# Pole kernels: the shift and the squares move to ScalarE, the poles come in quarters

### What is the reference?

```python
    xs = x[:, :, ::2, ::2]
    alpha = jnp.fft.fft2(xs)
    lam1 = jnp.fft.fftfreq(Sy).astype(jnp.float32) / dty * two_pi * 1j
    lam2 = jnp.fft.fftfreq(Sx).astype(jnp.float32) / dtx * two_pi * 1j
    wp1 = wp1r + 1j * wp1i
    wp2 = wp2r + 1j * wp2i
    inv1 = 1.0 / (wp1[None, :, :, :] - lam1[:, None, None, None])
    inv2 = 1.0 / (wp2[None, :, :, :] - lam2[:, None, None, None])
    t1 = jnp.einsum('biox,oikp->bikpx', alpha, inv1)
    res1 = jnp.einsum('bikpx,xikq,ikpq->bkpq', t1, inv2, res)
```

### Which lines change?

ScalarE now makes the shifted imaginary part (`wd`) and the two squares (`sq`) for each chunk, two chunks ahead of its PSUM copies, and signals `squared`. `lam` is made with its sign reversed, so that it can be ScalarE's bias. VectorE starts a chunk with the sum of the squares. `wi` and `wr` come in quarters of 1024 poles, imaginary first, with one semaphore for each pair of quarters.

```diff
--- before.py
+++ after.py
@@ -971,13 +971,16 @@
     N = CH * KP
     with ExitStack() as local:
         wr, wi = (net.sb(local, k, [P, 2, N]) for k in ("wr", "wi"))
-        den, re, im = (net.sb(local, k, [P, 2, BANK]) for k in ("den", "re", "im"))
+        den, re, im, wd = (net.sb(local, k, [P, 2, BANK]) for k in ("den", "re", "im", "wd"))
+        sq = net.sb(local, "sq", [P, 2, 2, BANK])
         dft = net.sb(local, "dft", [P, 3, P])
         grid, lam = net.sb(local, "grid", [P, 2, 3]), net.sb(local, "lam", [P, 2])
         freq = net.sb(local, "freq", [P, 1])
         acc = net.ps(local, "acc", [P, 2, 2, BANK])
         consts, inverse, transformed, kept = (net.sem(local, k) for k in ("consts", "inverse", "transformed", "kept"))
-        poles = [net.sem(local, f"poles{n}") for n in range(2)]
+        shift_known, squared = net.sem(local, "shift_known"), net.sem(local, "squared")
+        PARTS = 4
+        poles = [net.sem(local, f"poles{p}") for p in range(2 * PARTS)]
         block = local.enter_context(nc.Block())
         CHUNKS = N // BANK
         PER = BANK // KP
@@ -990,8 +993,12 @@
 
                 sp.dma_start(grid[:, n, :], ins[name][:, 0:3].to_broadcast([P, 3])).then_inc(consts, 16)
             for n, name in enumerate(("wp1", "wp2")):
-                sp.dma_start(wr[:, n, :], ins[name + "r"].to_broadcast([P, N])).then_inc(poles[n], 16)
-                sp.dma_start(wi[:, n, :], ins[name + "i"].to_broadcast([P, N])).then_inc(poles[n], 16)
+                for q in range(PARTS):
+                    part = slice(N // PARTS * q, N // PARTS * q + N // PARTS)
+                    sp.dma_start(wi[:, n, part], ins[name + "i"][:, part].to_broadcast([P, N // PARTS])).then_inc(
+                        poles[PARTS * n + q], 16)
+                    sp.dma_start(wr[:, n, part], ins[name + "r"][:, part].to_broadcast([P, N // PARTS])).then_inc(
+                        poles[PARTS * n + q], 16)
 
         @block.vector
         def _(dve):
@@ -1001,25 +1008,20 @@
             v.drain()
             v.reciprocal(lam[:], lam[:])
             v.drain()
-            v.tensor_scalar(lam[:], lam[:], freq[:, 0:1], 2.0 * np.pi, ALU.mult, ALU.mult)
-            v.drain()
+            v.tensor_scalar(lam[:], lam[:], freq[:, 0:1], -2.0 * np.pi, ALU.mult, ALU.mult).then_inc(shift_known, 1)
             for n in range(2):
-                dve.wait_ge(poles[n], 32)
                 for k in range(CHUNKS):
-                    wr_k, wi_k = (tile_[:, n, BANK * k:BANK * k + BANK] for tile_ in (wr, wi))
+                    i = n * CHUNKS + k
+                    wr_k = wr[:, n, BANK * k:BANK * k + BANK]
                     den_k, re_k, im_k = (tile_[:, k % 2, :] for tile_ in (den, re, im))
-                    wait_past(dve, transformed, n * CHUNKS + k - 1)
-                    v.tensor_scalar(wi_k, wi_k, lam[:, n:n + 1], None, ALU.subtract)
-                    v.tensor_tensor(re_k, wr_k, wr_k, ALU.mult)
-                    v.drain()
-                    v.tensor_tensor(den_k, wi_k, wi_k, ALU.mult)
-                    v.drain()
-                    v.tensor_tensor(den_k, den_k, re_k, ALU.add)
+                    dve.wait_ge(squared, i + 1)
+                    wait_past(dve, transformed, i - 1)
+                    v.tensor_tensor(den_k, sq[:, k % 2, 0, :], sq[:, k % 2, 1, :], ALU.add)
                     v.drain()
                     v.reciprocal(den_k, den_k)
                     v.drain()
                     v.tensor_tensor(re_k, wr_k, den_k, ALU.mult)
-                    v.scalar_tensor_tensor(im_k, wi_k, -1.0, den_k, ALU.mult, ALU.mult).then_inc(inverse, 1)
+                    v.scalar_tensor_tensor(im_k, wd[:, k % 2, :], -1.0, den_k, ALU.mult, ALU.mult).then_inc(inverse, 1)
             v.drain()
 
         @block.tensor
@@ -1037,19 +1039,37 @@
         @block.scalar
         def _(act):
             a = nc.scalar
-            for n in range(2):
-                for k in range(CHUNKS):
-                    act.wait_ge(transformed, n * CHUNKS + k + 1)
-                    i = slice(PER * k, PER * k + PER)
-                    real, imag = (acc[:, k % 2, z, :].rearrange("p (i m) -> p i m", m=KP) for z in range(2))
-                    if n == 0:
-                        a.copy(g1[:, i, 0, :], real)
-                        a.copy(g1[:, i, 1, :], imag).then_inc(kept, 1)
-                    else:
-                        real, imag = (z.rearrange("p i (g m) -> p i g m", g=GROUP) for z in (real, imag))
-                        a.mul(g2[:, i, :, 0, :], imag, -1.0)
-                        a.copy(g2[:, i, :, 1, :], real)
-                        a.copy(g2[:, i, :, 2, :], imag).then_inc(kept, 1)
+
+            def square(i):
+                n, k = divmod(i, CHUNKS)
+                chunk = slice(BANK * k, BANK * k + BANK)
+                act.wait_ge(poles[PARTS * n + k * PARTS // CHUNKS], 32)
+                wait_past(act, inverse, i - 1)
+                a.activation(sq[:, k % 2, 1, :], wi[:, n, chunk], ACT.Square, bias=lam[:, n:n + 1])
+                a.activation(sq[:, k % 2, 0, :], wr[:, n, chunk], ACT.Square)
+                a.activation(wd[:, k % 2, :], wi[:, n, chunk], ACT.Identity, bias=lam[:, n:n + 1]).then_inc(squared, 1)
+
+            def keep(j):
+                n, k = divmod(j, CHUNKS)
+                act.wait_ge(transformed, j + 1)
+                i = slice(PER * k, PER * k + PER)
+                real, imag = (acc[:, k % 2, z, :].rearrange("p (i m) -> p i m", m=KP) for z in range(2))
+                if n == 0:
+                    a.copy(g1[:, i, 0, :], real)
+                    a.copy(g1[:, i, 1, :], imag).then_inc(kept, 1)
+                else:
+                    real, imag = (z.rearrange("p i (g m) -> p i g m", g=GROUP) for z in (real, imag))
+                    a.mul(g2[:, i, :, 0, :], imag, -1.0)
+                    a.copy(g2[:, i, :, 1, :], real)
+                    a.copy(g2[:, i, :, 2, :], imag).then_inc(kept, 1)
+            act.wait_ge(shift_known, 1)
+            square(0)
+            square(1)
+            for i in range(2, 2 * CHUNKS):
+                square(i)
+                keep(i - 2)
+            keep(2 * CHUNKS - 2)
+            keep(2 * CHUNKS - 1)
 
 
 def residues(net, source, scale_table, bias_table, g1, g2, coef):
```

### What did one profiled run look like?

How to read it: one execution, slowest core, us unless ns; L and a number is a source line. 1 busy time by engine, 2 the same in 40 slices (tenths; PEclk the granted TensorE clock), 3 DMA queues, 4 the chain that set the end, 5 groups by cost and what they waited for, 6 DMA issues and landing times. The chain is left out here.

```text
span 10977.4 us, 357918 instructions
## 1 busy us (share of the span) xinstructions
PE 8837.5 (81%) x158370; PEld 4448.7 (41%) x158370; DVE 9180.9 (84%) x10651; ACT 8401.7 (77%) x5579; POOL 0.2 (0%) x4
## 2 busy tenths in 40 slices
PE   0889879996665798688888888888888888888688
PEld 0344334333443686333333333333333333333355
DVE  6777756666777698799999999999999999998788
ACT  0555545554662543799999999999999999999698
POOL 0000000000000000000000000000000000000000
PEclk9999989998887999799999999999999999999899
DMA  7999879995673586555555555555555555555576
GB/s 286 249 258 256 237 217 264 263 263 211 273 276 108 169 279 234 94 107 109 112 109 106 107 108 108 112 108 106 109 107 108 111 110 108 106 106 98 154 216 194
DMA packets 1196580, 1826.06 MB, mean 166 GB/s; under 512 B 135201, under 2 KB 956449, under 8 KB 1124769
## 3 DMA queue, kind: packets, MB, share of 16 engines
q1 hardware_dynamic: 1195040, 1803.15, 65.0%
HBM read 717.88 MB, written 411.04 MB: 103 GB/s over the span
## 5 line engine op out<-in xcount | busy, mean ns | idle before, releaser
L1968 DVE SCALAR_TENSOR_TENSOR grown_ex<-ratio,ex 128x2048 f32<-128x2048 f32 x1024 | 2332.4, 2287 | 83.9 <-issue 33.3
L1846 ACT ACTIVATE ex<-ex 128x2048 f32<-128x2048 f32 x1024 | 1925.5, 1898 | 4.1
L2101 PE MATMUL out<-ex,kan_basis 32*32 32x512 f32 x32768 | 1427.5, 639 | 539.4 <-DVE z L1950 361.7
L2101 PE MATMUL out<-grown_ex,kan_basis 32*32 32x512 f32 x32768 | 1551.9, 629 | 55.3 <-DVE grown_ex L1968 42.8
L556 PE MATMUL conv<-uc,w 128*32 128x512 f32 x12288 | 1451.6, 598 | 17.2 <-DMA uc<-u 16.8
L1842 ACT ACTIVATE ex<-kin,offset 128x2048 f32<-128x2048 f32 x512 | 1013.3, 1991 | 48.2 <-PE out L2101 42.1
L463 ACT ACTIVATE v<-conv,cb 128x512 f32<-128x512 f32 x512 | 350.8, 685 | 907.2 <-PE conv L556 406.8
L2101 PEld LDWEIGHTS out<-grown_ex,kan_basis 32*32 32x32 f32 x32768 | 543.5, 106 | 657.6 <-issue 563.8
L2101 PEld LDWEIGHTS out<-ex,kan_basis 32*32 32x32 f32 x32768 | 395.1, 106 | 1001.2 <-issue 927.9
L556 PEld LDWEIGHTS conv<-uc,w 128*32 128x32 f32 x12288 | 495.7, 109 | 725.6 <-issue 674.5
L2240 DVE TENSOR_TENSOR d<-xt 128x2313 f32<-128x2313 f32 (+2 forms) x256 | 621.8, 2495 | 94.6 <-PE acc L2294 94.3
(11 more groups left out here) (282 smaller groups left out, 16020.4 us busy)
## 6 DMA issues: line engine op xcount, KB each, us to landing
uc<-u SPq DMA_DIRECT2D x2048, 129.0 KB, 3.5
xt<-in_x SPq DMA_DIRECT2D x128, 1024.0 KB, 7.4
t<-v SPq DMA_DIRECT2D x128, 1024.0 KB, 9.8
back_k<-ku SPq DMA_DIRECT2D x1024, 128.0 KB
xt<-in_x SPq DMA_DIRECT2D x32, 2048.0 KB, 7.6
xt<-t SPq DMA_DIRECT2D x64, 1024.0 KB, 6.8
tt<-t SPq DMA_DIRECT2D x64, 1024.0 KB, 12.0
x<-x SPq DMA_DIRECT2D x64, 1024.0 KB, 4.9
```

What stands on the lines that cost most here:

```text
L1846: a.activation(ex[:, j], ex[:, j], ACT.Exp, scale=-1.0).then_inc(exps, 1)
L1968: v.scalar_tensor_tensor(grown_ex[:, j % 2], ratio[:], LARGEST, ex[:, j], ALU.min, ALU.mult).then_inc(grown, 1)
L2101: last = m.matmul(out[rows(i), g, :], k["kan_basis"][rows(g), kind - 1, n, :], base[rows(g), cols(i)], start=(n == 0), stop=(n == BASES - ...
```

### How long did it take before?

| what | value |
|---|---|
| median of 3 runs | 10975.53 us (10970.5 to 10987.75) |
| the profiled execution | 10979.16 us |
| its span in the trace | 10977.4 us |
| granted TensorE clock over the span | 0.939 |
| busy: PE, DVE, ACT | 81%, 84%, 77% |
| first poles load issued | 3375.51 us |
| first and last reciprocal of the stage start | 3390.91 and 3501.15 us |
| next stage's first load issued | 3513.32 us |

### Faster or slower?

The kernel needs nearly the same time, 0.34% less.

The change made the kernel faster: 10942.9 us (median of 12 runs, 10928.31 to 10965.08) against 10981.33 us before (12 runs). The ratio is 0.9966, 95% interval 0.9958 to 0.9974, which is 29 to 46 us of 10981. The profiled execution spans 10936.5 us, 40.9 us less than the one of before.

A forecast was written before the change was run, and what follows sets the result against it. VectorE was taken to bound the stage; 28.8 us from fifteen shorter steps and 7.2 us from an earlier start made 36 us (0.33%) less, 10939.5 us, range 10928 to 10956.

The forecast's parts named there:

- the forecast for the stage: Stage of 16 chunks with no other work running: 36 us gained, all of it reaching the program's end.
- The fifteen steps: VectorE's chunk-to-chunk steps in the stage: each shorter by 1.92 us, 28.8 us in all.
- The step of VectorE's chunk: VectorE's time from one chunk to the next: 5.41 us instead of 7.33, read from the trace before.
- the way in which a slower kernel was feared: ScalarE's tile traffic doubles VectorE's operations in the stage: 45 us more, 11021 us; chance of slower 0.03.
- hold the high clock throughout: TensorE in the stage: about 1.7 us idle keeps its clock high, 3.7 us a chunk; otherwise 10961 us.
- the prediction's own estimate for a chunk at the low clock: TensorE's matmuls for one chunk, if held at the low clock: 6.8 us.
- The start: Before VectorE's first add in the stage: at about 3382.9 instead of 3390.14, 7.2 us gained.
- the first pair of quarters: First pole loads of the stage: landed near 3380.9, from 3375.5 plus 2.9 fixed plus 2.5 us.
- The three ScalarE operations: ScalarE's new work ahead of VectorE's first add: three operations at about 0.6 us each.
- ScalarE and TensorE as the next limit: Whether another engine takes over the stage: ScalarE about 3.5 us per 5.4, TensorE 3.7 at the high clock.

### Why was the prediction right, and where its terms were off?

The prediction said 10939.5 us, 36 us less; measured were 10942.9 and a ratio that stands for 37 us (29 to 46). The stage itself gained 34.3 us, and what follows it lasted the same in the two traces (7464.1 and 7463.7 us), so that the gain reached the end, as the prediction had it. That the whole program's figure comes so near the forecast is in part luck: single runs of either kernel spread over 25 to 37 us, and the forecast for the stage was 1.7 us too large.

**The main cause.** VectorE bounded the stage that makes the pole kernels, and the change took three of its seven operations per chunk onto ScalarE, which does them beside VectorE's reciprocal. VectorE's step from chunk to chunk fell from 7.33 to 5.40 us. The fifteen steps took 110.24 us before and 82.84 after: 27.4 us. With this part alone (poles still in whole 2 MB loads) the stage fell from 139.6 to 109.6 us and the ratio of the times was 0.9977 (0.9967 to 0.9986). With the whole change but each chunk's squares made only after VectorE had ended the chunk before, the step was 7.47 us, the stage 136.0 us and the ratio 1.0003 (0.9994 to 1.0013). With the quartered loads alone, VectorE doing everything, the step stayed at 7.32 us and the stage at 132.5. So the gain is the overlap, not the shorter list of instructions and not the earlier poles.

**The step of VectorE's chunk: right.** It was read as the stretch in the trace of before from the sum of squares to the end of the chunk, 5.41 us; measured 5.40. ScalarE's traffic did not stretch VectorE: the reciprocal took 3.353 us on average before and after. This settles the way in which a slower kernel was feared.

The two mean rows, before and after (line, engine, operation, shapes, count, busy us, mean ns, idle us):

```profile
L1019 DVE RECIPROCAL den<-den 128x512 f32<-128x512 f32 x16 | 53.7, 3353 | 1.2
```

```profile
L1021 DVE RECIPROCAL den<-den 128x512 f32<-128x512 f32 x16 | 53.6, 3353 | 1.2
```

The Trainium skill, "VectorE: DVE Perf Modes", section "First, the fixed hardware budget", says that a reciprocal is an iterated divide with a repeat count of 8. The trace agrees in kind: 3.353 us against 0.686 us for a sum of the same size.

**The fifteen steps: 28.8 us forecast, 27.4 measured.** The prediction had TensorE hold the high clock throughout, and this step failed for the first chunks. TensorE does hold it from the fourth chunk on (granted 1.00 from 3403 to 3460 us), with 1.7 us of idle time per chunk as forecast. But the first chunk comes after 17.6 us of idle time at a granted 0.50, the low one of the two levels. It takes 6.6 us against VectorE's 5.4 (the prediction's own estimate for a chunk at the low clock was 6.8). VectorE waited 1.54 us for it. It waited 0.17 us more after the third chunk, which was slow in part (granted 0.50 from 3398 to 3400 us): the prediction took it from one chunk of before that 2.2 us of idle time leave the clock high, and here it fell after 2.22. The two waits lengthened the fifteen steps by 1.9 us; a pause of 0.35 us in the steps before, which no engine caused as far as the trace shows, gave back some of it. With fifteen extra matmuls running until the first chunk the granted clock was 1.00, both waits were gone and the stage was 1.9 us shorter. Before the change the slow chunks cost the steps nothing, as VectorE's step of 7.33 us was longer than they. An engine that sets the pace and gets faster meets the slow states of its neighbour.

The Trainium skill, "TensorE: Matmul & The Clock Gate", section "What's actually happening", gives the clock two levels, 1.2 and 2.4 GHz, and the lower one after idleness. The trace agrees: 0.50 and 1.00 granted, and a pair of matmul rows takes 2.08 or 1.13 us.

**The start: 7.2 us forecast, 5.6 measured.** The prediction had the first pair of quarters land 5.4 us after its first issue, from a fixed 2.9 us and the pace of the big loads. It landed after 7.1 us. With SyncE holding back the other fourteen loads until the pair was there it landed after 5.4 us (one trace), so the miss is the cost of queueing them at once. In that run VectorE's first sum came 9.1 us after the stage's start, 7.3 earlier than before, as forecast. The three ScalarE operations were sized well, 1.88 us to VectorE's start against 1.8 to 2.0.

The Trainium skill, "ScalarE: Activation LUTs", section "What ACT_TABLE_LOAD costs", has a cost for an activation; worked out from it for 512 columns, an estimate is 0.71 us with a bias from a tile and 0.61 with an immediate one. The trace agrees: 0.72 and 0.70 us for the two with a bias from `lam`, 0.61 us for the one without.

**Behind the last sum: not in the forecast, 1.4 us gained.** The last chunk's matmuls started at 2.08 us a pair before and at 1.13 after. At the new step they did so in every trace where ScalarE ran ahead; with the old step they did so too in the run with the quartered loads alone, so what was lost before was in part chance. Why the clock stays up at the new step is not shown. Together: 27.4 + 5.6 + 1.4 = 34.3 us, from unrounded numbers. Two terms were too large by 3.0 us together, and the one that was missed makes up 1.4 of that, so the total is better than its terms.

**ScalarE and TensorE as the next limit: right but for the two waits.** Neither took over. ScalarE was busy for 33.6 of 57 us, about 3.2 us a chunk (forecast about 3.5), and TensorE kept 1.7 us of idle time per chunk.

### What carries over to other kernels?

In a stage with a chain of chunks, find the engine whose step sets the pace, and read the new step straight from the trace, from the first operation that stays to the end of the chunk. Moving work to another engine paid here because that engine ran ahead by a buffer; with no lead the same split was worth nothing that the times show. For the first loads of a stage, put the smallest usable piece alone at the head of the queue: here holding the rest back brought it 1.7 us sooner, and no later piece was missed.

### What was not expected of the hardware?

- Loads that are queued behind one already issued slowed it: 1 MB in two loads landed 5.4 us after its first issue when alone, 7.1 with fourteen more issued behind it. In the slow stretch the DMA engines were busy, at a low rate. After the change (columns: stretch, length, busy time and count of PE, PEld, DVE, ACT and POOL, granted clock, DMA share, GB/s):

```profile
3370.00:3374.00 4.00, 0.00 (x0) 0.00 (x0) 0.56 (x3) 0.00 (x0) 0.00 (x0) 0.50 0.91 206
...
3378.00:3391.00 13.00, 7.10 (x10) 3.01 (x11) 10.80 (x9) 4.22 (x8) 0.00 (x0) 0.53 1.03 413
```

The rate is 206 GB/s at a busy share of 0.91 in the first microseconds of the loads, and 413 at 1.03 later. It is back near 410 from 3375 us on, while SyncE still issues. What the engines spend the slow time on was not measured.

- In quarters the 8 MB of poles took about 25 us from first issue to last landing (3369.3 to 3394.2), in whole tiles 22.4 us (3375.5 to 3397.9). No engine waited for the late ones. The Trainium skill, "DMA: Bandwidth & Descriptors", section "Bandwidth", advises loads of at least 1 MiB for bandwidth; the traces agree for the whole (512 KB loads in the quarters, 2 MB otherwise), while the first piece came sooner in small loads.

- Eight extra matmuls raised the clock but ended 4.83 us before the first chunk, and this ran at the low one; an idle 1.70 us between chunks never lowered it from the fourth chunk on. The last gap alone does not decide it: with each chunk's squares made only after VectorE's chunk before, chunks began at the high clock after 3.77 us of idle time (1.12 us for the first pair) and at the low one after 2.07 (2.08 us).
